# Attention of a two-layer block: exponential two query tiles ahead, projections in even and values in odd steps, probability and value products as three rounded products

## The chip, the cores and the metric

The kernel runs on one core of one Trainium2 chip. The metric is device time in microseconds (us), the median of several executions. One execution was also recorded by the hardware profiler; its trace has every instruction with its start and its duration.

The engines are named as in the profile: PE multiplies matrices (PEld is its weight loading), DVE is the vector engine, ACT the scalar engine, POOL the general-purpose engine, SP issues transfers. PSUM is the memory into which PE writes: eight banks of 512 float32 columns, `ps[:, 0]` to `ps[:, 7]`.

## The reference

Two layers act on x of shape (2, 1024, 256). Layer 0 (a selective state-space scan and routed experts) and the experts of layer 1 are not touched here. The attention of layer 1, for 16 heads, on the normalised x:

```
qs, ksem = x @ wq_sem, x @ wk_sem                       # 64 columns per head
qg, kg   = rope(x @ wq_geo), rope(x @ wk_geo)           # 64 columns per head
v        = x @ wv                                       # 128 columns per head
scores   = g * qs.ksem / 8 + (1 - g) * qg.kg / 8        # g: one gate per head
scores   = where(causal, scores, -1e9)
out      = (softmax(scores) @ v) @ wo                   # summed over heads
```

## The kernel before

Everything is written out by hand: each engine has its own program, in which instructions run in the order written, and semaphores hold an instruction back until another engine has reached a count.

In attention one **iteration** is one head of one batch: 32 of them, in eight groups of four (c = 0 to 3: batch 0 head even, batch 0 head odd, batch 1 head even, batch 1 head odd; `hh` is 0 for the even head). Values are computed for two heads at once, in the even one. One iteration has eight steps, qt = 0 to 7, one for each tile of 128 queries; causality makes step qt work on qt + 1 tiles of keys. In step qt PE does, in this order:

- `transposes(it, qt)` (L906): the qt + 1 blocks of probabilities in `pb` are transposed into banks 4 and 5, in chunks of up to four blocks; a chunk may be written when the chunk two before it has been taken out (semaphore `s_pl`).
- `scores(it, qt + 2)` (L856 to L858, L879): scores of the tile two steps later into banks 0 and 1 or 2 and 3, as three products of rounded parts (the helper `three`), and a bf16 product that adds the causal mask.
- extras: `output(it, g)` (L916), probabilities times values of the query tile pair g into bank 6, plain float32 products; `project_out` (L856 to L858), its result times wo, again into bank 6; `values` and `piece`, the projections of the values and of queries and keys of the next iteration, into bank 7.

A number split by `three` is held as a high part rounded to the type float32r and the rest, also float32r: a·b is taken as high·high + low·high + high·low.

The other engines, for step qt before the change: ACT copies the transposed chunks to `pt` (L985, `probs`), then takes the exponential of tile qt + 1 into `pb` (L998), rounds an output (L1014), and for each piece copies two 32-row blocks of bank 7 (L1005, L1006, `swap`) and rounds the rotated piece (L1010, `rounded`). DVE takes the maximum of tile qt + 1 (L1069), forms the low parts (L1075 of queries and keys, L1089 of the output), multiplies a piece by the cosines (L1081, `turned`), adds the projected output to the result (L1097), copies the values out of bank 7 (L1085), and once per group of four splits the weights of the next two heads (L1110 to L1127). POOL adds the rotation (L1196, L1199).

Two dictionaries place the extras: pieces in steps 2, 3, 5 and 6, values in steps 0, 1, 4 and 7.

Of the kernel before, what the change touches and what calls it, by code (L numbers as in the profile page):

```python
# [16 lines left out]
P = 128  # L17
# [48 lines left out]
def build(nc, x_in, a_log, d_param, xproj, dtproj, dt_bias, w13_0, w2_0,  # L66
          router1, w13_1, w2_1, shared13, shared2, wqk, wv_pairs, wo_h, gate_logit, rope, out):
    ctx = ExitStack()
    with ctx:
# [199 lines left out]
        v = sbo("v", [P, 8, 2 * P])  # L269
        pt = [sbo("pt0", [P, 6, 2 * P]), sbo("pt1", [P, 8, 2 * P])]  # L270
        over.close()
# [80 lines left out]
        s_T = sem("probs_transposed")  # L352
        s_pl = sem("probs_copied")
# [4 lines left out]
        s_a7 = sem("bank7_swapped")  # L358
        s_e7 = sem("bank7_taken")
        s_t2 = sem("rotated")  # L360
# [456 lines left out]

        V01, V23, Q0, K0, V45, Q1, K1_, V67 = range(8)

# [4 lines left out]
        def second_fill(pair, p):  # L824

            return 4 + 12 * pair + 8 + p + 1
        PIECE = {2: 0, 3: 1, 5: 2, 6: 3}
        VALUE = {0: 0, 1: 1, 4: 2, 7: 3}

# [30 lines left out]
        def att_pe(pe):  # L860
# [79 lines left out]
            def body(hp, c, last):  # L940
                it, pair = 4 * hp + c, 2 * hp + c // 2
                b, hh = c // 2, c % 2
                next_b = ((c + 1) % 4) // 2
                for qt in range(8):
                    transposes(it, qt)
                    if qt < 6:
                        scores(it, qt + 2, hh)
                    elif not last:
                        scores(it, qt + 2, 1 - hh)
                    if qt == 0 and not first(it):  # L950
                        if hh == 1:
                            pe.wait_ge(s_e7, value_fill(pair, 3))
                        output(it - 1, 3, 1 - hh)
                    if qt == 1 and not first(it):
                        project_out(it - 1, 3, 1 - hh)
                    if qt in (2, 4, 6):
                        output(it, qt // 2 - 1, hh)
                    if qt in (3, 5, 7):
                        if qt == 3 and b == 0:
                            pe.wait_ge(s_wos, 2 * hp + hh + 1)  # L960
                        project_out(it, qt // 2 - 1, hh)
                    if qt in VALUE and hh == 0:
                        if qt == 0 and b == 0:
                            pe.wait_ge(s_wvs, hp + 1)
                        values(VALUE[qt], b, value_fill(pair, VALUE[qt]))
                    if qt in PIECE and not last:
                        p = PIECE[qt]
                        if qt == 2 and next_b == 0:
                            pe.wait_ge(s_ws, 2 * hp + c // 3 * 2 + (1 - hh) + 1)
                        piece(p, next_b, 1 - hh, piece_fill(pair, hh, p))  # L970
            heads_loop(pe, body)
# [3 lines left out]
        def att_act(act):  # L975

            def probs(it, qt):

                for ci, j0, j1 in chunks(qt):
                    act.wait_ge(s_T, CHUNKS * it + ci + 1)  # L980
                    g = qt // 2
                    if qt % 2 == 0 and j0 == 0:
                        w(act, s_b6, output_fill(it, g - 2) if g >= 2 else output_fill(it - 1, g + 2))
                    cols = slice((qt % 2) * P, (qt % 2 + 1) * P)
                    act.copy(pt[g % 2][:, j0:j1, cols], ps[:, 4 + ci % 2, 0:(j1 - j0) * P].rearrange("p (j q) -> p j q", q=P)).then_inc(s_pl, 1)  # L985

# [36 lines left out]
            act.activation(R1.weight[:, :, K1], R1.logit[:, :, E1], ACT.Exp, scale=-1.0).then_inc(s_w1a, 1)  # L1023
            exp_tile(0, 0, 0)

            def body(hp, c, last):
                it, pair, hh = 4 * hp + c, 2 * hp + c // 2, c % 2
                n0 = 4 * (it + 1)
                for qt in range(8):
                    probs(it, qt)  # L1030
                    if qt < 7 or not last:
                        exp_tile(it, qt + 1, hh)
                    if qt == 0 and not first(it):
                        output(it - 1, 3)
                    if qt in (2, 4, 6):
                        output(it, qt // 2 - 1)
                    if qt in PIECE and not last:
                        p = PIECE[qt]
                        swap(n0 + p, p, piece_fill(pair, hh, p))
                    if qt in (3, 4, 6, 7) and not last:  # L1040
                        p = {3: 0, 4: 1, 6: 2, 7: 3}[qt]
                        rounded(n0 + p, p, 1 - hh)
            heads_loop(act, body)
# [18 lines left out]
        def att_dve(dve):  # L1062

            def max_tile(it, qt, par):
# [17 lines left out]

            def values(m, fill):
# [58 lines left out]
            split_wo(1, 1)  # L1142
            max_tile(0, 0, 0)

            def body(hp, c, last):
# [4 lines left out]
                for qt in range(8):  # L1150
                    if qt < 7 or not last:
                        max_tile(it, qt + 1, hh)
                    if qt == 0 and not first(it):
                        rest(n0 - 1, 3, hh)
                    if qt in (4, 5, 7) and not last:
                        p = {4: 0, 5: 1, 7: 2}[qt]
                        rest(n0 + p, p, 1 - hh)
                    if qt == 0 and not first(it):
                        output(it - 1, 3)
                    if qt == 1 and not first(it):  # L1160
                        add_out(it - 1, 3, prev_b, 1 - hh)
                    if qt in (2, 4, 6):
                        output(it, qt // 2 - 1)
                    if qt in (3, 7):
                        invert(it, qt // 7, hh)
                    if qt in (3, 5, 7):
                        add_out(it, qt // 2 - 1, b, hh)
                    if qt in VALUE and hh == 0:
                        values(VALUE[qt], value_fill(pair, VALUE[qt]))
                    if qt in PIECE and not last:  # L1170
                        p = PIECE[qt]
                        turned(n0 + p, p)
                    if qt == 1 and c == 2 and not last_pair(hp):
                        dve.wait_ge(s_b7, piece_fill(pair - 1, 1, 3))
                        split_qk(2 * hp + 2, 0)
                    if qt == 1 and c == 3 and not last_pair(hp):
                        dve.wait_ge(s_b7, first_fill(pair, V67))
                        split_qk(2 * hp + 3, 1)
                        split_values(hp + 1)
                    if qt == 4 and c == 3 and not last_pair(hp):  # L1180
                        dve.wait_ge(s_b6, project_fill(it - 1, 3))
                        split_wo(2 * hp + 2, 0)
                    if qt == 4 and c == 0 and not first(it):
                        dve.wait_ge(s_b6, project_fill(it - 1, 3))
                        split_wo(2 * hp + 1, 1)
# [589 lines left out]
```

## Time and profile before

| | |
|---|---|
| median of 3 runs | 1939.61 us (1938.34 to 1941.7) |
| profiled execution: its own time | 1932.8 us |
| profiled execution: span of its instructions | 1931.2 us |
| attention: first exponential to last output rest | 443.2 to 1496.9 us |
| PE busy | 1739.7 us, 90% of the span |
| DVE busy | 1135.7 us, 59% |
| ACT busy | 1025.4 us, 53% |
| POOL busy | 804.0 us, 42% |

Busy time is the union of an engine's instructions. A matmul's record reaches past the start of the next one, since matmuls are pipelined and their ends are modelled; what a matmul costs PE is the distance from its start to the next start. "Idle before" in a row is the time from the modelled end of the previous instruction, so a true gap on PE is longer than the idle time shown.

### The profile page before, as it was taken

To read this page: it belongs to the slowest core of one execution; us is meant where nothing else is said; L and a number is where in the kernel's file an instruction comes from. 1 tells how busy PE (TensorE), PEld (TensorE's weight loads), DVE (VectorE), ACT (ScalarE), POOL (GpSimd) and SP (SyncE) were. 2 spreads that over 40 slices of the span, in tenths; PEclk is the share of its full clock that TensorE was granted. 3 is DMA by queue.
4 is the path that set the end of the run, shared out by engine and by line. 5 is a ranking of instruction groups with operands and counts; after the bars stand their busy time and mean duration, and the time that the engine had idled before them with its cause. 6 is when DMAs were issued, how large, how long until landed. Compare 5 with 4: busy or idle time off the path is not lost.

```text
span 1931.2 us, 34013 instructions
## 1 busy us (share of the span) xinstructions
PE 1739.7 (90%) x9530; PEld 1380.0 (71%) x9530; DVE 1135.7 (59%) x2173; ACT 1025.4 (53%) x2244; POOL 804.0 (42%) x788
## 2 busy tenths in 40 slices
PE   6399989338999999999999999999999899999998
PEld 2265657327878878888888788788888577777787
DVE  4799953685655555555655555555555343433487
ACT  4599923014656656565656566565655344444322
POOL 1489941423344434344444444343442233222274
PEclk9699999568999999999999999999999899999999
DMA  4752249200000000000000000000100899999733
GB/s 140 284 195 98 103 146 281 89 0 17 20 20 6 21 20 6 25 14 13 26 11 19 20 6 19 20 6 25 39 12 17 268 319 322 321 316 312 224 110 96
DMA packets 100409, 193.36 MB, mean 100 GB/s; under 512 B 15460, under 2 KB 59748, under 8 KB 97748
## 3 DMA queue, kind: packets, MB, share of 16 engines
q1 hardware_dynamic: 58836, 108.76, 17.9%
q0 software_dynamic: 17152, 47.67, 7.6%
q10 hardware_dynamic: 24336, 35.98, 5.5%
q8 instruction: 30, 0.49, 0.1%
q14 instruction: 55, 0.45, 0.1%
HBM read 140.84 MB, written 51.51 MB: 100 GB/s over the span
## 4 chain that ended last, share of the span: by engine, by line
PE 75%; DVE 8%; issue 6%; ACT 5%; DMA 2%; POOL 1%; ACTq 1%; SPq 0%; DVEq 0%; POOLq 0%
PE ps L916 12%; PE ps L856 9%; PE ps L582 9%; PE ps L858 9%; PE ps L857 9%; PE ps L599 6%; PE ps L1662 5%; PE ps L906 5%; PE ps L1656 3%; PE ps L573 2%; PE ps L590 2%; DVE negmax L1069 1%; ACT pb L998 1%; ACT sw L1006 1%; ACTq L501 1%
## 5 line engine op out<-in xcount | busy, mean ns | idle before, releaser
L1196 POOL TENSOR_TENSOR sw<-sw,rope_t 64x512 f32<-64x512 f32 x128 | 164.1, 1282 | 594.8 <-ACT sw L1006 594.8
L916 PE MATMUL ps<-pt,v 128*128 128x256 f32 (+1 forms) x1280 | 278.9, 365 | 8.0 <-DVE v L1085 7.0
L998 ACT ACTIVATE pb<-ps,negmax 128x128 f32<-128x128 f32 (+7 forms) x256 | 190.5, 744 | 146.6 <-DVE negmax L1069 146.6
L916 PEld LDWEIGHTS ps<-pt,v 128*128 128x128 f32 x1280 | 234.5, 191 | 36.9 <-issue 7.1
L985 ACT COPY pt<-ps 128x512 f32<-128x512 f32 (+3 forms) x384 | 171.3, 481 | 84.8 <-PE ps L906 70.6
L906 PE MATMUL ps<-ident,pb 128*128 128x128 f32 x1152 | 173.0, 277 | 46.1 <-ACT pb L998 44.8
L550 POOL DMA_DIRECT2D w2r<-in_w x148 | 77.2, 522 | 319.3 <-PE ps L599 274.1
L1199 POOL TENSOR_TENSOR t<-t,sw 64x512 f32<-64x512 f32 x128 | 185.6, 1450 | 32.7 <-POOL sw L1196 16.0
L906 PEld LDWEIGHTS ps<-ident,pb 128*128 128x128 f32 x1152 | 132.4, 141 | 85.5 <-ACT pb L998 33.1
L1069 DVE TENSOR_REDUCE negmax<-ps 128x1 f32<-128x128 f32 (+7 forms) x256 | 191.4, 748 | 0.0
L1081 DVE TENSOR_TENSOR t<-ps,rope_t 128x512 f32<-128x512 f32 x128 | 88.6, 692 | 172.6 <-ACT sw L1006 172.5
L633 DVE SCALAR_TENSOR_TENSOR ga<-th,ps 128x176 f32<-128x176 f32 x148 | 50.1, 338 | 227.5 <-ACT th L614 227.5
L1089 DVE TENSOR_TENSOR otl<-ps,otr 128x256 fp32r<-128x256 f32 x128 | 54.3, 424 | 201.5 <-ACT otr L1014 201.5
L582 PE MATMUL ps<-w13r,xt 128*128 128x352 f32 x496 | 169.4, 464 | 0.0
L1347 POOL TENSOR_TENSOR hc<-state,crow 128x1024 f32<-128x1024 f32 x64 | 151.3, 2377 | 36.1 <-DVE state L1445 30.2
L856 PE MATMUL ps<-qkr 128*128 128x512 f32 (+3 forms) x384 | 152.0, 396 | 10.9 <-DVE slot L459 10.9
L599 PE MATMUL ps<-w2r,ht 88*128 88x256 f32 x592 | 153.9, 383 | 3.9 <-DMA w2r<-in_w 3.9
L1445 DVE TENSOR_TENSOR_SCAN state<-decay,ps 128x1024 f32<-128x1024 f32 x64 | 145.1, 2280 | 11.0 <-PE ps L1656 9.5
L1097 DVE SCALAR_TENSOR_TENSOR xr<-ps,rinv,xr 128x256 f32<-128x256 f32 x256 | 112.1, 480 | 39.0 <-PE ps L858 36.9
L858 PE MATMUL ps<-qkl,qkr 128*128 128x512 f32 (+3 forms) x384 | 133.5, 348 | 0.0
L857 PE MATMUL ps<-qkr,qkl 128*128 128x512 f32 (+3 forms) x384 | 133.5, 348 | 0.0
L856 PE MATMUL ps<-xnr,wr 128*128 128x512 f32 x256 | 109.7, 429 | 16.0 <-DVE t L1081 16.0
(206 smaller groups left out, 4055.5 us busy)
## 6 DMA issues: line engine op xcount, KB each, us to landing
w13r<-in_w SPq DMA_DIRECT2D x124, 352.0 KB, 5.5
w2r<-in_w POOLq DMA_DIRECT2D x148, 176.0 KB, 5.7
result<-yy ACTq DMA_DIRECT2D x148, 128.0 KB, 4.8
crow<-c_rows SPq DMA_DIRECT2D x32, 512.0 KB, 3.5
t<-sorted SPq DMA_DIRECT2D x124, 128.0 KB, 5.2
sorted<-zeros ACTq DMA_DIRECT2D x15, 1024.0 KB, 16.9
hc<-in_w SPq DMA_DIRECT2D x24, 352.0 KB, 4.9
wraw<-in_wqk SPq DMA_DIRECT2D x16, 256.0 KB, 2.7
```

What stands on the lines that cost most here:

```text
L582: last = pe.matmul(ps[:, GU_BANK[b % 2], 0:2 * INNER], r.xt[:, b % 2, c * P:(c + 1) * P], r.w13[:, b, c], start=c == 0, stop=c == DC - 1)
L599: last = pe.matmul(ps[:, DN_BANK[b % 2], 0:D], r.ht[:, b % 2, c], r.w2[:, b, c], start=c == 0, stop=c == 1)
L856: pe.matmul(out_ap, a_r, b_r, start=start, stop=False)
L857: pe.matmul(out_ap, a_l, b_r, start=False, stop=False)
L858: return pe.matmul(out_ap, a_r, b_l, start=False, stop=stop)
L906: last = pe.transpose(ps[:, 4 + ci % 2, (j - j0) * P:(j - j0 + 1) * P], pb[:, qt % 2, j * P:(j + 1) * P], ident[:])
L916: last = pe.matmul(ps[:, 6, c0:2 * P], v[:, j, hd], pt[g % 2][:, j, c0:2 * P], start=j == 0, stop=j == 2 * g + 1)
L985: act.copy(pt[g % 2][:, j0:j1, cols], ps[:, 4 + ci % 2, 0:(j1 - j0) * P].rearrange("p (j q) -> p j q", q=P)).then_inc(s_pl, 1)
L998: act.activation(pb[:, qt % 2, 0:cols], ps[:, bank:bank + 2, :].rearrange("p a n -> p (a n)")[:, 0:cols], ACT.Exp, bias=negmax[:, par, qn: ...
L1069: dve.tensor_reduce(negmax[:, par, qn:qn + 1], ps[:, bank:bank + 2, :].rearrange("p a n -> p (a n)")[:, 0:cols], AX.X, ALU.max, negate=Tru ...
L1196: g.tensor_tensor(sw[64:128, p % 2, :], sw[64:128, p % 2, :], rope_t[64:128, 1, (p // 2) * 512:(p // 2 + 1) * 512], ALU.mult).then_inc(s_t ...
L1199: g.tensor_tensor(t1[64:128, p % 2, :], t1[64:128, p % 2, :], sw[64:128, p % 2, :], ALU.add).then_inc(s_rot, 1)
```

## The change

In attention:

- Probabilities are no longer one float32 tile. ACT copies each transposed chunk to `ptr` in float32r (semaphore `s_pr`), and DVE then subtracts it from the chunk in PSUM to make `ptl` (`s_pl`, which PE waits for). The values are treated likewise: ACT copies bank 7 to `vr`, DVE makes `vl`, and only then is bank 7 free.
- `output` uses `three` on these parts in place of one float32 product.
- ACT takes the exponential of tile qt + 2 in step qt (before: qt + 1), and DVE the maximum of tile qt + 2. Two tiles are done ahead of the loop.
- Pieces stand in the even steps, ahead of `output`; values stand in the odd steps of the even head, behind `project_out`.
- The order on ACT and DVE in each step is written anew, and the splits of weights on DVE are moved to other steps.

```diff
-                    last = pe.matmul(ps[:, 6, c0:2 * P], v[:, j, hd], pt[g % 2][:, j, c0:2 * P], start=j == 0, stop=j == 2 * g + 1)
+                    last = three(pe, ps[:, 6, c0:2 * P], vr[:, j, hd], vl[:, j, hd], ptr[g % 2][:, j, c0:2 * P], ptl[g % 2][:, j, c0:2 * P],
+                                 j == 0, j == 2 * g + 1)
...
 (PE, in step qt, behind transposes and scores)
-                    if qt == 0 and not first(it):
...
-                        piece(p, next_b, 1 - hh, piece_fill(pair, hh, p))
+                    if qt % 2 == 0:
+                        p, g = qt // 2, qt // 2 - 1
+                        if not last:
+                            if p == 0 and next_b == 0:
+                                pe.wait_ge(s_ws, 2 * hp + c // 3 * 2 + (1 - hh) + 1)
+                            piece(p, next_b, 1 - hh, piece_fill(pair, hh, p))
+                        if g >= 0:
+                            output(it, g, hh)
+                        elif not first(it):
+                            if hh == 1:
+                                pe.wait_ge(s_e7, value_fill(pair, 3))
+                            output(it - 1, 3, 1 - hh)
+                    else:
+                        g = qt // 2 - 1
+                        if g >= 0:
...
+                            project_out(it, g, hh)
+                        elif not first(it):
+                            project_out(it - 1, 3, 1 - hh)
+                        if hh == 0:
+                            m = qt // 2
...
+                            values(m, b, value_fill(pair, m))
...
 (ACT)
-                    act.copy(pt[g % 2][:, j0:j1, cols], ps[:, 4 + ci % 2, 0:(j1 - j0) * P].rearrange("p (j q) -> p j q", q=P)).then_inc(s_pl, 1)
+                    act.copy(ptr[g % 2][:, j0:j1, cols], ps[:, 4 + ci % 2, 0:(j1 - j0) * P].rearrange("p (j q) -> p j q", q=P)).then_inc(s_pr, 1)
+            def values(m, fill):
+                act.wait_ge(s_b7, fill)
+                act.copy(vr[:, 2 * m:2 * m + 2, :].rearrange("p i d -> p (i d)"), ps[:, 7, :]).then_inc(s_vr, 1)
...
                 for qt in range(8):
                     probs(it, qt)
+                    if qt % 2 == 0:
+                        p = qt // 2
+                        if qt > 0 and not last:
+                            rounded(n0 + p - 1, p - 1, 1 - hh)
+                        elif qt == 0 and not first(it):
+                            rounded(4 * it + 3, 3, hh)
+                        if qt == 6 and not last:
+                            exp_tile(it, 8, hh)
+                        if not last:
+                            swap(n0 + p, p, piece_fill(pair, hh, p))
+                        if qt == 2:
+                            take_output(qt)
+                        if qt < 6:
+                            exp_tile(it, qt + 2, hh)
+                        if qt != 2:
+                            take_output(qt)
+                    else:
+                        if qt < 6 or not last:
+                            exp_tile(it, qt + 2, hh)
+                        if hh == 0:
+                            values(qt // 2, value_fill(pair, qt // 2))
...
 (DVE)
+            def probs(it, qt):
+                for ci, j0, j1 in chunks(qt):
+                    dve.wait_ge(s_pr, CHUNKS * it + ci + 1)
+                    g = qt // 2
+                    o = (slice(None), slice(j0, j1), slice((qt % 2) * P, (qt % 2 + 1) * P))
+                    dve.tensor_tensor(ptl[g % 2][o], ps[:, 4 + ci % 2, 0:(j1 - j0) * P].rearrange("p (j q) -> p j q", q=P),
+                                      ptr[g % 2][o].bitcast(F32), ALU.subtract).then_inc(s_pl, 1)
...
-                dve.wait_ge(s_b7, fill)
-                dve.tensor_copy(v[:, 2 * m:2 * m + 2, :].rearrange("p i d -> p (i d)"), ps[:, 7, :]).then_inc(s_e7, 1)
+                dve.wait_ge(s_vr, n)
+                o = vr[:, 2 * m:2 * m + 2, :].rearrange("p i d -> p (i d)")
+                dve.tensor_tensor(vl[:, 2 * m:2 * m + 2, :].rearrange("p i d -> p (i d)"), ps[:, 7, :], o.bitcast(F32), ALU.subtract).then_inc(s_e7, 1)
...
                 for qt in range(8):
+                    probs(it, qt)
+                    if qt < 6 or not last:
+                        max_tile(it, qt + 2, hh)
+                    if qt % 2 == 0:
...
+                            rest(n0 + p - 1, p - 1, 1 - hh)
...
+                            turned(n0 + p, p)
...
+                            output(it, qt // 2 - 1)
...
+                    else:
+                        if qt in (3, 7):
+                            invert(it, qt // 7, hh)
+                        if qt > 1:
+                            add_out(it, qt // 2 - 1, b, hh)
+                        elif not first(it):
+                            add_out(it - 1, 3, prev_b, 1 - hh)
+                        if hh == 0:
+                            values(qt // 2, 4 * pair + qt // 2 + 1)
```

## Rows read from the trace of the kernel before

**Rows 1.** Window of four iterations: length, busy time of each engine, granted clock

```profile
898.00:1031.00 133.00, 126.75 (x772) 108.40 (x771) 76.20 (x143) 80.14 (x177) 56.39 (x55) 1.00 0.05 16
```

**Rows 2.** Chain that ended last: start, length; the same product four iterations apart

```profile
666.38 2.44 PE ps L916 x12
...
799.01 2.44 PE ps L916 x12
```

**Rows 3.** Timeline of PE: start, length, line, what, [idle before]

```profile
971.50 0.33 PE L906 MATMUL ps<-ident,pb 128*128 128x128 f32 x1 [1.37 <-ACT pb L998]
...
977.10 0.38 PE L906 MATMUL ps<-ident,pb 128*128 128x128 f32 x2
...
978.07 0.36 PE L856 MATMUL ps<-wor,otr 128*128 128x256 f32 x1
978.27 0.28 PE L857 MATMUL ps<-wor,otl 128*128 128x256 f32 x1
...
978.86 0.28 PE L856 MATMUL ps<-wvr,xnr 128*128 128x256 f32 x1
...
981.50 0.27 PE L858 MATMUL ps<-qkl,qkr 128*128 128x128 f32 x1
981.61 0.23 PE L879 MATMUL ps<-maskb,ident_b 128*128 128x128 bf16 x1
981.68 0.87 PE L916 MATMUL ps<-pt,v 128*128 128x256 f32 x4
982.31 0.48 PE L856 MATMUL ps<-xnr,wr 128*128 128x512 f32 x1
...
983.78 0.60 PE L906 MATMUL ps<-ident,pb 128*128 128x128 f32 x4
...
985.31 0.36 PE L856 MATMUL ps<-wor,otr 128*128 128x256 f32 x1
...
997.01 0.93 PE L906 MATMUL ps<-ident,pb 128*128 128x128 f32 x7
...
998.13 2.60 PE L916 MATMUL ps<-pt,v 128*128 128x256 f32 x12
1000.48 0.48 PE L856 MATMUL ps<-xnr,wr 128*128 128x512 f32 x1
```

**Rows 4.** Timeline of PE, a later stretch of the same pair of iterations

```profile
1005.65 0.27 PE L906 MATMUL ps<-ident,pb 128*128 128x128 f32 x1
...
1006.29 0.23 PE L879 MATMUL ps<-maskb,ident_b 128*128 128x128 bf16 x1
1006.98 3.50 PE L916 MATMUL ps<-pt,v 128*128 128x256 f32 x16 [0.46 <-DVE v L1085]
...
1037.02 0.33 PE L906 MATMUL ps<-ident,pb 128*128 128x128 f32 x1 [1.37 <-ACT pb L998]
```

**Rows 5.** Single lines of DVE: count, shortest/median/longest ns

```profile
L1075 DVE TENSOR_TENSOR qkl<-t,qkr x128: 675/685/1764, 413.6 to 1469.6; 128x512 fp32r<-128x512 f32 x128
...
L1081 DVE TENSOR_TENSOR t<-ps,rope_t x128: 685/692/695, 404.1 to 1465.8; 128x512 f32<-128x512 f32 x128
...
L1089 DVE TENSOR_TENSOR otl<-ps,otr x128: 409/425/427, 453.5 to 1496.9; 128x256 fp32r<-128x256 f32 x128
```

**Rows 6.** Groups by line and form on ACT, 690 to 1460 us: count, busy us, mean ns

```profile
L985 ACT COPY pt<-ps 128x512 f32<-128x512 f32 x140 | 79.7, 586 | 8.0 <-PE ps L906 5.8
...
L1005 ACT COPY sw<-ps 32x512 f32<-32x512 f32 x94 | 54.3, 578 | 57.1 <-PE ps L858 54.5
...
L998 ACT ACTIVATE pb<-ps,negmax 128x896 f32<-128x896 f32 x24 | 24.3, 1012 | 11.3 <-DVE negmax L1069 11.3
```

**Rows 7.** Timeline of DVE and ACT: when each starts on what PE has finished

```profile
977.30 0.69 DVE L1085 COPY v<-ps 128x512 f32<-128x512 f32 x1 [0.61 <-PE ps L858]
...
1006.17 0.68 DVE L1085 COPY v<-ps 128x512 f32<-128x512 f32 x1
...
1010.53 0.37 ACT L1014 CAST otr<-ps 128x256 fp32r<-128x256 f32 x1 [2.74 <-PE ps L916]
```

More of the change, by code:

```diff
@@ L352, in build @@
         s_T = sem("probs_transposed")
-        s_pl = sem("probs_copied")
+        s_pr = sem("probs_rounded")
+        s_pl = sem("probs_split")
         s_b6 = sem("bank6_filled")
@@ L816, in project_fill @@
             return 8 * it + 2 * g + 2
-        V01, V23, Q0, K0, V45, Q1, K1_, V67 = range(8)
+        Q0, V01, K0, V23, Q1, V45, K1_, V67 = range(8)
         def first_fill(pair, n):
@@ L949, in body @@
                         scores(it, qt + 2, 1 - hh)
-                    if qt == 0 and not first(it):
[L951 to L969, printed above, removed]
-                        piece(p, next_b, 1 - hh, piece_fill(pair, hh, p))
+                    if qt % 2 == 0:
[13 more added lines that the diff above has]
+                        if g >= 0:
+                            if g == 0 and b == 0:
+                                pe.wait_ge(s_wos, 2 * hp + hh + 1)
+                            project_out(it, g, hh)
[3 more added lines that the diff above has]
+                            m = qt // 2
+                            if m == 0 and b == 0:
+                                pe.wait_ge(s_wvs, hp + 1)
+                            values(m, b, value_fill(pair, m))
@@ L1024, in att_act @@
             exp_tile(0, 0, 0)
+            exp_tile(0, 1, 0)
             def body(hp, c, last):
@@ L1028, in body, with take_output @@
                 n0 = 4 * (it + 1)
+                def take_output(qt):
+                    if qt > 0:
+                        output(it, qt // 2 - 1)
+                    elif not first(it):
+                        output(it - 1, 3)
                 for qt in range(8):
                     probs(it, qt)
[L1031 to L1042, printed above, removed]
+                    if qt % 2 == 0:
[19 more added lines that the diff above has]
+                            values(qt // 2, value_fill(pair, qt // 2))
             heads_loop(act, body)
@@ L1150, in body @@
                 for qt in range(8):
[L1151 to L1172, printed above, removed]
@@ L1173, in body @@
-                    if qt == 1 and c == 2 and not last_pair(hp):
+                    probs(it, qt)
+                    if qt < 6 or not last:
+                        max_tile(it, qt + 2, hh)
+                    if qt % 2 == 0:
+                        p = qt // 2
+                        if qt > 0 and not last:
+                            rest(n0 + p - 1, p - 1, 1 - hh)
+                        elif qt == 0 and not first(it):
+                            rest(4 * it + 3, 3, hh)
+                        if not last:
+                            turned(n0 + p, p)
+                        if qt > 0:
+                            output(it, qt // 2 - 1)
+                        elif not first(it):
+                            output(it - 1, 3)
+                    else:
[3 more added lines that the diff above has]
+                            add_out(it, qt // 2 - 1, b, hh)
+                        elif not first(it):
+                            add_out(it - 1, 3, prev_b, 1 - hh)
+                        if hh == 0:
+                            values(qt // 2, 4 * pair + qt // 2 + 1)
@@ L1174, in body @@
+                    if qt == 3 and c == 2 and not last_pair(hp):
                         dve.wait_ge(s_b7, piece_fill(pair - 1, 1, 3))
@@ L1178, in body @@
                         split_qk(2 * hp + 3, 1)
+                    if qt == 3 and c == 3 and not last_pair(hp):
+                        dve.wait_ge(s_b7, first_fill(pair, V67))
                         split_values(hp + 1)
-                    if qt == 4 and c == 3 and not last_pair(hp):
+                    if qt == 5 and c == 3 and not last_pair(hp):
                         dve.wait_ge(s_b6, project_fill(it - 1, 3))
                         split_wo(2 * hp + 2, 0)
-                    if qt == 4 and c == 0 and not first(it):
+                    if qt == 3 and c == 0 and not first(it):
                         dve.wait_ge(s_b6, project_fill(it - 1, 3))
```

12 lines of the change are left out of this document (7 added, 5 removed).

## The prediction

> **What bounds the kernel now.** I read the page's engine table and slices first: PE is the busiest engine, and attention is the long stretch at 90% and more, at full clock. In the window view, four iterations take 133.0 us, with PE busy for 126.75 [rows 1]; DVE and ACT are busy for 57% and 60%. So PE's own work sets most of the time, and the rest is what it waits for: 133.0 - 126.75 = 6.25 us by modelled ends. A record of 0.28 us is followed by the next start after 0.12 [rows 3], so each true gap is 0.16 longer; with some 15 gaps in four iterations that makes 8.6, or **4.3 us of waiting per pair of iterations**. The timeline shows the largest: 1.53 us at step 0 of the even head (0.64 behind values in the odd head's step 0), where the exponential of the next tile was late [rows 3, 4]. The pair from 971.50 to 1037.02 takes 65.5 us [rows 3, 4]; the chain gives 799.01 - 666.38 = 132.6 us for four iterations [rows 2], so the other pair, in which DVE also splits weights, takes 67.1. Mean pair: 66.3, and 16 pairs make the stage. I work per pair.
>
> **PE's work.** A float32 product of a 128x256 block is two instructions. Twelve instructions (ten of 256 columns, two of 128) last 1000.48 - 998.13 = 2.35 us, four (two and two) 982.31 - 981.68 = 0.63 [rows 3]; so one of 256 columns costs 0.215 and one of 128 costs 0.10. A head has 32 and 8: 7.68 us. Rounded products with a weight load each, as in the projection, step by (978.86 - 978.27) / 5 = 0.118 at 256 columns, and by 0.11 at 128 (981.50 to 981.61) [rows 3]. The new output has 48 and 12: 6.98. That is -0.70 per head, -1.40 per pair. A rounded product that follows another type costs 0.20 in place of 0.118 [rows 3]; before, four pieces and two values projections per pair stood behind a float32 output, now all eight pieces stand behind the bf16 mask: two times 0.08 more. **Work: -1.24 per pair.** Transposes, scores, pieces and projections keep their cost.
>
> The bounds: if the new shape went at the projection's first-product cost throughout (0.20), the output would cost 0.08 x 60 = 4.8 more per head, and the change would lose much; the projection has the same operand shapes and alternating weights, so I take 0.118.
>
> **DVE and ACT.** Twelve subtractions per head are new on DVE: 6 of 512 columns, 2 each of 384, 256 and 128. The nearest rows are L1081 (bank and SBUF, 512 columns, 0.692) and L1089 (256 columns, 0.425) [rows 5]; interpolated, 6 x 0.69 + 2 x 0.56 + 2 x 0.425 + 2 x 0.29 = 6.7 us. With DVE's 76.2 / 4 = 19.05 [rows 1] that is 25.8 of some 33 per head: 78%, no bound by itself. A values copy becomes a subtraction of the same length. ACT gets four values copies per pair at 0.59 [rows 6]: 20.0 + 1.2 = 21.2 per head, 64%.
>
> L1075, with both operands in SBUF, takes 0.675 to 1.764 us, while L1081 and L1089, with one operand in PSUM, never stray by more than 0.02 [rows 5]. The Trainium skill (SBUF — State Buffer, "SBUF: two separate sides") says that a VectorE operation with two SBUF inputs and a GpSimd one exclude each other for a whole instruction, and the rows agree; the subtractions read one operand from PSUM, so by that rule they stay at 0.69. If they strayed like L1075's longest, the 0.69s would be 1.76.
>
> **What goes.** The exponential two tiles ahead is done a whole step before PE asks for it: the waits of transposes for L998 should go entirely, and with them those behind the splits, since a step of slack is longer than a split. I take away the 4.3.
>
> **What comes.** Handover times: PE's end to the next engine's start 0.20 (977.10 to 977.30), DVE's end to PE's start 0.13 (1006.85 to 1006.98) [rows 3, 4, 7].
>
> (a) Values to piece. Bank 7 is now free only after an ACT copy (0.59) and a DVE subtraction (0.69): 0.20 + 0.59 + 0.03 + 0.69 + 0.13 = 1.64 us after PE's last values product, where before it was one copy. Next come transposes and scores, then the piece that waits. At the odd head's step 0 they cover 1006.29 - 1005.65, and 0.05 for the mask, 0.69 [rows 4]: wait 0.95. At the even head's step 6, 998.13 - 997.01 = 1.12 [rows 3]: wait 0.5, and ACT is late there, since the 1.0 us exponential of the last tile [rows 6] stands ahead of the values copy and itself waits for a maximum behind two subtractions: 0.9. At steps 2 and 4 the cover lies around the 1.53 of step 3 (983.78 to 985.31 [rows 3]), a little below 1.64 or a little above with ACT late: 0.2 each.
>
> (b) Output to projection. Rounding on ACT 0.37 and the rest on DVE 0.425 [rows 5, 7] with handovers: 0.2 + 0.37 + 0.03 + 0.425 + 0.13 = 1.15 us. At step 1 the cover is 978.07 - 977.10 = 0.97 [rows 3]: wait 0.2, in both heads. In step 2 ACT has the piece's two copies (2 x 0.58 [rows 6]) ahead of the rounding and DVE the rotation (0.69) behind them, while the output is only 0.7 us long: the rest is ready 1.95 after the output, against a cover of 1.53: 0.4, in both heads. In step 6 of the odd head ACT's queue from the last exponential on (two chunk copies, a rounding, the next exponential, two swap copies, the output's rounding) ends later than PE by some 0.7.
>
> Sum: 0.95 + 0.9 + 0.4 + 0.4 + 0.8 + 0.7 = 4.15; with 0.2 for what a split of weights on DVE still delays, **4.35 per pair come**.
>
> **Sum.** -1.24 - 4.3 + 4.35 = -1.19 per pair, times 16 = **-19 us**: the new waits take all that the old ones gave, and what is left is the shorter output. The profiled execution has 1932.8; 1931.2 of it is the span, and the median of the runs is 6.8 above it. So 1914 profiled, and 1939.6 - 19 = **1921 us** for the median. Bounds of the new waits: if ACT and DVE are always ready, 0.95 + 0.5 + 0.4 = 1.85, say 2.2 with the 0.2s of the handovers; if each head has one more ACT exponential of 1.1 in the way, 4.4 + 2.2 = 6.6.
>
> **The rivals.**
>
> *ACT and DVE keep up (0.16).* The share of 64% on ACT speaks for it, the bursts in even steps against it. New waits 2.2: (-1.24 - 4.3 + 2.2) x 16 = -53, so 1886.
>
> *The new chains cancel the gain (0.13).* New waits near 5.5: within 4 us of 1940. For it: every chain from PE to PE now has two engines in a row, against one for the old values copy.
>
> *The order on ACT decides, and it is slower (0.22).* In even steps ACT does chunk copies, a rounding, swap copies, an exponential and the output's rounding in that order, and the chunk copies that free banks 4 and 5 stand behind the exponential, which waits for DVE's maximum, which stands behind DVE's subtractions. If one 1.1 us exponential per head is met on the path, waits are 6.6: (-1.24 - 4.3 + 6.6) x 16 = +17, so 1957; it decides from new waits of 5.8 on. For it: before, DVE's part in freeing a chunk was none, and now PE waits for DVE's count too; against it, each chunk has a bank of its own and a step of time before it is wanted again. The Trainium skill (TensorE: Matmul & The Clock Gate, "Architectural detail") says that ACT and DVE take their instructions strictly in order; that rule is this rival's ground, and the trace agrees: the records of both stand in the order written.
>
> *The change does not do what it says (0.02)*: rounded products at 0.20, by the bound above 0.08 x 60 x 32 = 154 on top of the forecast; 2075.
>
> **How the numbers follow.** My forecast, a gain of 4 to 40 us, has 0.47, with a range of its own from 1900 to 1935. Faster by over 0.2% (3.9 us, about what a measurement of this kernel tells from no change) is 0.47 + 0.16 = 0.63; same 0.13; slower 0.24. The range: 1885 leaves a twentieth below, 1946 some 0.13 above.
>
> **What would show it.** Right: L916's records gone, with rounded products of the output stepping by 0.118, and no wait of transposes for L998. In their place waits of pieces (PE for the DVE values subtraction) of about 1 us at the odd head's step 0 and 0.9 at the even head's step 6, and waits of projections for the output's rest; DVE near 78% in the stage; four iterations in 127 to 131 us, at full clock. Wrong: steps of 0.2 in the output; transposes that wait for the probabilities' subtraction (rival three); PE idle under 1.5 us per iteration pair (rival one); subtractions longer than 0.7.

## The result, and the profile after

The changed kernel takes 1966.03 us (median of 10 runs, 1958.76 to 1974.52), the kernel before 1939.32 in the same series: ratio 1.0135, 95% interval 1.0109 to 1.0161. It is **slower by 26 us**. The forecast was 1921, with a range up to 1946; both the sign and the range missed. The profiled execution took 1965.5 us.

The page of the changed kernel: engines, the granted TensorE clock in 40 slices, and the queues that load program code (packets, MB, share of time).

```profile
PE 1734.5 (88%) x10170; PEld 1404.9 (72%) x10170; DVE 1306.5 (67%) x2557; ACT 1039.5 (53%) x2308; POOL 778.3 (40%) x788
...
PEclk9699999569999999999989999899999899999999
...
q8 instruction: 82, 1.34, 0.3%
q14 instruction: 83, 0.68, 0.1%
```

The two queue lines of the kernel before:

```profile
q8 instruction: 30, 0.49, 0.1%
q14 instruction: 55, 0.45, 0.1%
```

PE is busy for less time than before (1734.5 against 1739.7 us) and yet the span is 33 us longer. Two lines were not in the sum: the granted clock is at 8 tenths in two slices in the middle of the attention (982 to 1031 and 1227 to 1277 us), where the kernel before shows 9 throughout, and q8 loads 82 packets of code where it loaded 30. The waits of PE in the changed kernel, 690 to 1460 us (total, times, longest):

```profile
PE ps L858 <- DVE otl L1126: 20.1, 39, 0.9
PE ps L858 <- DVE vl L1122: 18.9, 27, 1.0
PE ps L908 <- issue: 15.1, 5, 3.2
PE ps L860 <- issue: 10.1, 5, 2.4
```

The first two are the waits that were forecast: projections for the output's rest, pieces for the values' rest. No transposes wait for L1005, the exponential. The last two lines are new: five times each, PE stood still and waited for nothing that the profile can name (that is what "issue" means). The timeline of PE at one of the five (start, length, line, what, [idle before]):

```profile
981.78 0.28 PE L860 MATMUL ps<-wol,otr 128*128 128x256 f32 x1
985.03 0.47 PE L908 MATMUL ps<-ident,pb 128*128 128x128 f32 x1 [2.98 <-issue]
985.16 0.67 PE L858 MATMUL ps<-qkr 128*128 128x384 f32 x1
985.62 0.52 PE L859 MATMUL ps<-qkr,qkl 128*128 128x384 f32 x1
988.01 0.48 PE L860 MATMUL ps<-qkl,qkr 128*128 128x384 f32 x1 [1.86 <-issue]
...
988.95 0.63 PE L859 MATMUL ps<-xnr,wl 128*128 128x512 f32 x1
989.38 0.63 PE L860 MATMUL ps<-xnl,wr 128*128 128x512 f32 x1
...
993.79 0.28 PE L859 MATMUL ps<-ptr,vl 128*128 128x256 f32 x1
993.91 0.28 PE L860 MATMUL ps<-ptl,vr 128*128 128x256 f32 x1
```

This is step 0 of the first iteration of a group of four: the place where PE's loop jumps back. PE stops 3.0 us before the first transpose, does one transpose and two products, and stops again for 1.9 us in the middle of a score whose operands are all there. Behind that, a rounded product of 512 columns steps by 0.43 us (988.95 to 989.38), where it took 0.24 elsewhere; from 993.8 on, 256 columns step by 0.12 again. Windows of the changed kernel (length, busy times, granted clock, transfers) show the clock of these stretches beside the rest of a group:

```profile
983.20:994.00 10.80, 7.11 (x26) 6.07 (x27) 2.48 (x5) 2.61 (x6) 3.74 (x5) 0.53 0.10 31
857.00:983.00 126.00, 117.73 (x811) 104.85 (x809) 95.32 (x185) 78.40 (x178) 48.19 (x49) 1.00 0.05 16
```

Here the clock falls during the first stop: in 985.00 to 986.20 us the granted clock is 0.50, its lower level of 1.2 GHz, and it stays there until 993.6. And code is loaded in the middle of the stage: in the group of 984 to 1122 us the changed kernel's queues show

```profile
q8 instruction: 10, 0.16, 0.5%
q14 instruction: 8, 0.07, 0.2%
```

ten packets of 16 KB on q8 in a turn of the loop; around the jump, from 980 to 990 us, there are four. The kernel before shows no line of q8 between 708 and 1260 us; its code, once loaded, stayed. One turn of PE's loop had 768 matmuls, each with a weight load; it now has 848.

The new subtractions, and L1111, the low parts of queries and keys (count, shortest/median/longest ns), answer to [rows 5]:

```profile
L1105 DVE TENSOR_TENSOR ptl<-ps,ptr x384: 278/616/694, 446.7 to 1520.2; 128x512 fp32r<-128x512 f32 x128, 128x128 fp32r<-128x128 f32 x32, 128x384 fp32r<-128x384 f32 x32
...
L1111 DVE TENSOR_TENSOR qkl<-t,qkr x128: 680/682/1606, 415.7 to 1498.0; 128x512 fp32r<-128x512 f32 x128
```

### The profile page after: what moved, and what is told of

Same layout as the page of the kernel before. It is cut to its first block, busy times and chain, and to the rows that moved or that the text cites. A ratio compares the mean times of both kernels' runs of the same rounds, so it can differ in the third digit from the quotient of the medians.

```text
span 1963.9 us, 36054 instructions
## 1 busy us (share of the span) xinstructions
PE 1734.5 (88%) x10170; PEld 1404.9 (72%) x10170; DVE 1306.5 (67%) x2557; ACT 1039.5 (53%) x2308; POOL 778.3 (40%) x788
## 4 chain that ended last, share of the span: by engine, by line
PE 60%; DVE 16%; issue 9%; ACT 9%; DMA 3%; ACTq 1%; POOL 1%; DVEq 0%; SPq 0%; POOLq 0%
PE ps L858 10%; PE ps L586 9%; PE ps L860 9%; PE ps L859 9%; PE ps L603 6%; PE ps L1704 5%; DVE negmax L1096 4%; DVE ptl L1105 3%; PE ps L1698 3%; ACT pb L1005 2%; PE ps L908 2%; PE ps L577 2%; PE ps L594 2%; DVE vl L1122 2%; ACT ptr L992 2%
## 5 line engine op out<-in xcount | busy, mean ns | idle before, releaser
L1005 ACT ACTIVATE pb<-ps,negmax 128x128 f32<-128x128 f32 (+7 forms) x256 | 190.3, 743 | 227.0 <-DVE negmax L1096 225.8
L1105 DVE TENSOR_TENSOR ptl<-ps,ptr 128x512 fp32r<-128x512 f32 (+3 forms) x384 | 200.8, 551 | 55.7 <-ACT ptr L992 54.6
L1241 POOL TENSOR_TENSOR t<-t,sw 64x512 f32<-64x512 f32 x128 | 165.6, 1294 | 48.0 <-DVE t L1117 31.8
L859 PE MATMUL ps<-ptr,vl 128*128 128x256 f32 (+1 forms) x640 | 182.9, 286 | 0.0
L860 PE MATMUL ps<-ptl,vr 128*128 128x256 f32 (+1 forms) x640 | 182.0, 284 | 0.0
L992 ACT CAST ptr<-ps 128x512 fp32r<-128x512 f32 (+3 forms) x384 | 172.3, 487 | 14.2 <-PE ps L908 12.6
L858 PE MATMUL ps<-ptr,vr 128*128 128x256 f32 (+1 forms) x640 | 175.9, 275 | 3.6 <-DVE xr L1134 2.8
L858 PE MATMUL ps<-xnr,wr 128*128 128x512 f32 x256 | 118.4, 463 | 44.3 <-DVE vl L1122 27.2
L1012 ACT COPY sw<-ps 32x512 f32<-32x512 f32 x128 | 74.2, 579 | 148.2 <-PE ps L860 145.6
L908 PEld LDWEIGHTS ps<-ident,pb 128*128 128x128 f32 x1152 | 127.8, 141 | 24.1 <-issue 16.2
```

Of the source, the lines that this page charges most:

```text
L858: pe.matmul(out_ap, a_r, b_r, start=start, stop=False)
L859: pe.matmul(out_ap, a_l, b_r, start=False, stop=False)
L860: return pe.matmul(out_ap, a_r, b_l, start=False, stop=stop)
L908: last = pe.transpose(ps[:, 4 + ci % 2, (j - j0) * P:(j - j0 + 1) * P], pb[:, qt % 2, j * P:(j + 1) * P], ident[:])
L992: act.copy(ptr[g % 2][:, j0:j1, cols], ps[:, 4 + ci % 2, 0:(j1 - j0) * P].rearrange("p (j q) -> p j q", q=P)).then_inc(s_pr, 1)
L1005: act.activation(pb[:, qt % 2, 0:cols], ps[:, bank:bank + 2, :].rearrange("p a n -> p (a n)")[:, 0:cols], ACT.Exp, bias=negmax[:, par, qn: ...
```

## The experiments

Theory F (fetch): PE's loop is now longer than what stays loaded, and is fetched again at each of its five jumps back. Theory C (chains): the loss is the new waits over two engines. All ratios are to the kernel before on the same chip in the same series; its median there was 1938.03 for the first four, 1939.81 for the next four, 1937.76 for the last three.

**First four: where the 26 us come from**

*e1, PE's program straight.* The groups of four are written out one behind the other for PE alone.

```diff
-            with eng.Fori(1, PAIRS_H - 1) as hp:
-                four(hp, False)
+            for hp in range(1, PAIRS_H - 1):      # PE only
+                four(hp, False)
```

> The changed kernel, with PE's program of the attention written out straight in place of a loop over groups of four iterations (the other engines keep their loops). Theory F (fetch): the loss comes from five jumps back of PE's loop, each of which leaves PE without instructions for 3.2 and 2.0 us and then at half clock for 5.3 us, about 7.7 us in all; so 5 x 7.7 = 38 us go: 1926 to 1932 us, ratio to before 0.993 to 0.997, no wait of PE put down to issue above 1 us, and four iterations in 129 to 131 us throughout. Theory C (chains): the loss is the new chains over two engines, ACT then DVE, and PE's gaps at the jumps only stand in place of waits for them: 1960 to 1970 us, ratio 1.010 to 1.016.

1930.72 us, ratio 0.9978 (0.9958 to 0.9998). By the medians that is 35 us less than the changed kernel with its loop, by the two ratios to before 30, for the same instructions. Its waits of PE, 690 to 1460 us, and a window of one group:

```profile
PE ps L862 <- DVE otl L1130: 25.7, 45, 1.6
PE ps L862 <- DVE vl L1126: 20.4, 29, 1.0
```

```profile
853.20:984.60 131.40, 123.01 (x849) 109.86 (x849) 97.89 (x190) 81.31 (x185) 52.51 (x55) 1.00 0.05 17
```

PE's waits put down to issue are gone, the clock is 1.00 throughout, and a group takes 131.4 us. In the changed kernel it takes 137.9 from jump to jump, in the mean of four (first transposes at 709.29 and 1260.97): 6.5 us per jump, 33 for five. q8 loads code here too (66 packets in all), but without a stop: what costs is the jump, not the loading. F, with the time in its range and the ratio just above it.

*e2, the same for the kernel before.*

> The kernel before, with PE's program of the attention written out straight as well. Theory F: its loop showed no fetch of PE's instructions after the first turn and no gap at the jumps, so writing it out changes nothing: ratio 0.998 to 1.002. If a jump cost something in any loop: ratio below 0.995.

1933.9 us, 0.9975 (0.996 to 0.9991): a small gain of some 5 us, a little more than expected. It does not touch the argument: the straight form is worth 30 to 35 us where code is fetched at the jumps and 5 where it is not. The two runs also show whose code q8 carries: only PE's program was rewritten, and q8 went from 82 to 66 packets and from 30 to 61, while q14 stayed at 83 and at 55.

*e3, the order alone.* The changed order, exponential two tiles ahead, with one float32 part as before.

```diff
-                    last = three(pe, ps[:, 6, c0:2 * P], vr[:, j, hd], vl[:, j, hd], ptr[g % 2][:, j, c0:2 * P], ptl[g % 2][:, j, c0:2 * P],
-                                 j == 0, j == 2 * g + 1)
+                    last = pe.matmul(ps[:, 6, c0:2 * P], v[:, j, hd], pt[g % 2][:, j, c0:2 * P], start=j == 0, stop=j == 2 * g + 1)
...
-                    probs(it, qt)                 # DVE: subtractions; ACT's copy now signals s_pl
```

> The changed kernel with its order of steps, but with probabilities and values as one float32 part and the output as one float32 product again (ACT copies the chunks, DVE copies the values, no subtractions). PE's loop has as many instructions as before. Theory F: no gaps at the jumps. PE's work per pair of iterations is that of before plus 0.16 us, and of the new waits those with two engines in a row shrink: from 4.35 to some 1.9 per pair, against 4.3 before: -2.2 x 16 = -36 us, about 1904 us, ratio 0.978 to 0.988; then the order is worth more than the products in parts. Theory C gives no less, since all chains are short again. If the order gives nothing by itself: ratio 0.998 or more.

**1882.04 us, 0.9701 (0.9678 to 0.9724): faster than both kernels**, and by more than was expected. PE in 700 to 1240 us, its waits and the window:

```profile
PE ps L856 <- DVE otl L1107: 1.7, 9, 0.2
```

```profile
700.00:1240.00 540.00, 536.82 (x3328) 472.21 (x3327) 329.14 (x611) 333.87 (x758) 225.72 (x232) 1.00 0.05 17
```

PE is busy for 536.82 of 540 us. The waits of before are gone and nothing has come in their place; I had left 1.9 us per pair, and find 1.7 + 9 x 0.16 = 3.1 in some eight pairs, 0.4 per pair. So the order was right, and the products in parts, for all that they are shorter on PE, cost 49 us (e1 against e3, by the medians) before any jump of PE is counted.

*e4, two of the three products.* The length of the loop as before, everything else as changed.

```diff
-                    last = three(pe, ps[:, 6, c0:2 * P], vr..., vl..., ptr..., ptl..., ...)
+                    pe.matmul(o, vr[:, j, hd], ptr[g % 2][:, j, c0:2 * P], start=j == 0, stop=False)
+                    last = pe.matmul(o, vr[:, j, hd], ptl[g % 2][:, j, c0:2 * P], start=False, stop=j == 2 * g + 1)
```

> The changed kernel with its loop, but the output leaves out one of its three products (low part of the values times high part of the probabilities), so that PE's loop has as many matmuls as before the change, 80 fewer per turn. It computes a less exact output. Theory F: the length of the loop decides, so the gaps of 3.2 and 2.0 us at the jumps and the fetches of PE's instructions in the middle of the stage are gone, and four iterations take 123 to 127 us (80 x 0.118 = 9.4 us less work than the written-out form, of which later waits take a part). Theory C: gaps at the jumps stay as they are, about 137.6 - 9.4 = 128 us or more.

1905.33 us, 0.9827 (0.98 to 0.9854). PE's waits, 700 to 1240 us, and its code queue over the whole execution:

```profile
PE ps L858 <- DVE otl L1127: 38.1, 38, 2.1
PE ps L858 <- DVE vl L1123: 15.6, 21, 1.1
```

```profile
q8 instruction: 30, 0.49, 0.1%
```

With 768 matmuls per turn the stops at the jumps are gone, and q8 is back at 30: the length of the loop decides. The time missed what F expected of it: four iterations take 128.1 us in the mean, not 123 to 127, and by time alone theory C would do as well; the stops decide. PE has some 9.4 us less work per group than e1, 75 in all, and the kernel is only 25 faster; 38.1 us of waits for the output's rest stand in the window. Most of what PE was spared comes back as waits for DVE.

**Next four: what the products in parts cost**

*e5, one tile ahead.* As e3, with maximum and exponential of tile qt + 1 in step qt.

```diff
-                        exp_tile(it, qt + 2, hh)     # and max_tile(it, qt + 2, hh) on DVE
+                        exp_tile(it, qt + 1, hh)     # and max_tile(it, qt + 1, hh) on DVE
```

> As the kernel of the order alone (float32 output, pieces in even and values in odd steps, 1882 us), but with maximum and exponential one tile ahead as before the change. Theory X: the second tile ahead is what removes the waits of the transposes for the exponential; without it they come back, 3 to 4 us per pair of iterations, and the time is 1925 to 1945 us, ratio 0.993 to 1.003. Theory Y: the even placing of pieces and values does it, as no step is short any more; then 1880 to 1895 us, ratio 0.97 to 0.978.

1917.74 us, 0.9897 (0.9853 to 0.994): between the two, nearer to X. In 700 to 1240 us the transposes wait again:

```profile
PE ps L906 <- ACT pb L1002: 9.8, 24, 0.8
```

The second tile ahead is worth 0.9897 - 0.9701, about 38 us; the other 20 are left for the even placement, the moved splits and the rest of the new order, which were not taken apart.

*e6, values freed early.* ACT copies bank 7 to a tile in SBUF and so frees it; DVE rounds and subtracts there. PE's program is straight, as in e1.

```diff
-                act.copy(vr[:, 2 * m:2 * m + 2, :].rearrange("p i d -> p (i d)"), ps[:, 7, :]).then_inc(s_vr, 1)
+                act.copy(vf[:, 0], ps[:, 7, :]).then_inc(s_e7, 1)
...
+                dve.tensor_copy(o, vf[:, 0]).then_inc(s_vc, 1)
```

> As the changed kernel with PE's program straight (1931 us), but bank 7 is free after one ACT copy of the values to SBUF; DVE rounds and subtracts from there, 0.42 us more per copy on DVE. Theory V: the chain values, ACT, DVE, piece costs 2.25 us per pair as predicted, and more than the output's chain; without it 1890 to 1905 us, ratio 0.975 to 0.983, and no wait of pieces for DVE's values subtraction. Theory D: what costs is that DVE is late with everything, since the twelve subtractions per head stand ahead of all else; the waits then move to the output's rest, and the time stays at 1920 to 1935 us.

1929.22 us, 0.9961 (0.9937 to 0.9985): as e1, and in theory D's range. PE's waits, 700 to 1240 us:

```profile
PE ps L864 <- DVE otl L1137: 29.9, 38, 3.1
PE ps L864 <- ACT vf L1030: 2.5, 8, 0.4
```

In the same window e1 had 20.2 for the output's rest and 14.2 for the values. The waits for the values went, and those for the output's rest took their place. But DVE's added work is only a part of the reason. ACT's program still loops, and it too stops at its jump; with this edit it stops there a second time (waits of ACT, 690 to 1460 us), and PE's longest waits stand behind these stops:

```profile
ACT ptr L1000 <- issue: 11.7, 5, 2.6
ACT sw L1020 <- issue: 7.5, 5, 1.9
```

```profile
974.15 0.39 PE L864 MATMUL ps<-wor,otr 128*128 128x256 f32 x1 [2.32 <-DVE otl L1137]
```

From 700 to 1240 us the five waits at ACT's jumps sum to 11.9 us here and to 4.8 in e1, so they are 7.1 of the 9.7 us by which the waits for the output's rest grew. Without these 7.1 the time would be some 1922 us, an estimate: still in D's range and above V's, but most of the growth is not DVE's work.

*e7, no subtractions.* As e1, without DVE's twelve subtractions per head: the low parts of the probabilities stay zero, so PE does the same products on less exact operands.

```diff
-                    probs(it, qt)                    # DVE
...
+            for k in range(2):
+                dve.memset(ptl[k][:].bitcast(F32), 0.0)
```

> As the changed kernel with PE's program straight (1931 us), but DVE's twelve subtractions of the probabilities per head are left out: the low parts are zero once and for all, so the output is less exact; PE does the same products, and a chunk is free after ACT's copy. Theory D: DVE's lateness is the cost, and without the subtractions only the bare handovers of the values remain (about 1.6 us per pair): 1865 to 1885 us, ratio 0.963 to 0.973, below the kernel of the order alone since the products are 1.4 us per pair shorter. Theory V: the values' chain is the larger part; only some 1.5 us per pair go, 1900 to 1912 us.

1887.95 us, 0.9753 (0.9723 to 0.9783): 43 less than e1, three above theory D's range and far from V's. The waits, 700 to 1240 us:

```profile
PE ps L862 <- DVE vl L1117: 10.5, 18, 0.8
PE ps L862 <- DVE otl L1121: 1.8, 10, 0.2
```

Those for the output's rest have all but gone, and those for the values have shrunk from 14.2 to 10.5, though neither chain was touched. So most of the 49 us are the subtractions; by these waits they cost through making DVE late with other work.

*e8, the order alone, straight.*

> As the kernel of the order alone (1882 us), with PE's program straight. Its loop is as long as before the change and showed no fetch of PE's instructions in the middle of the stage. Theory F: the loop costs nothing but the jump, 0 to 5 us as in the kernel before: 1877 to 1884 us, ratio 0.967 to 0.972. If straight code helped by itself, as much as the 35 us that it gave the changed kernel: below 1860.

1883.64 us, 0.971 (0.9666 to 0.9754), as with the loop. Straight code gives much only where the loop does not stay loaded.

**Last three: the same theories in other kernels**

*e9, a long loop.* e3 with PE's loop over two groups per turn: a body twice as long, two jumps back.

```diff
-            with eng.Fori(1, PAIRS_H - 1) as hp:
-                four(hp, False)
+            with eng.Fori(0, (PAIRS_H - 2) // 2) as j:
+                four(2 * j + 1, False)
+                four(2 * j + 2, False)
```

> The kernel of the order alone (1882 us with its loop, 1884 straight), with PE's loop turning three times over two groups of four iterations each in place of six times over one: the same instructions in the same order, a body twice as long, two jumps back. Theory F: a body longer than what stays loaded is fetched again at each jump, with gaps of PE put down to issue and half clock behind them, some 7 us each as in the changed kernel: 1894 to 1902 us, ratio 0.976 to 0.981. If it was something in the changed kernel's code and not the length of the loop: as before, 1880 to 1886 us, and no gap.

1892.45 us, 0.9763 (0.9725 to 0.9802), some 10 us above e3. Its waits of PE in 440 to 1450 us and its code queue:

```profile
PE ps L911 <- issue: 5.6, 2, 2.9
```

```profile
q8 instruction: 67, 1.10, 0.3%
```

Two stops at the two jumps, and 67 packets in place of 30, in a kernel that has none of the products in parts. The time is just below what was expected and the ratio just inside: there is one stop per jump here, not two, and the granted clock falls behind the first alone (0.50 in 826 to 828 us; 1.00 behind the stop before 1078.49). Stops and slow stretch come to some 7 of the 10 us, an estimate from these rows. The interval overlaps that of e8, so for this kernel the stops are shown by the trace more firmly than by the time.

*e10, maximum first.* As e1, on DVE the maximum ahead of the subtractions.

```diff
-                    probs(it, qt)
                     if qt < 6 or not last:
                         max_tile(it, qt + 2, hh)
+                    probs(it, qt)
```

> The changed kernel with PE's program straight (1931 us), with DVE taking the maximum of tile qt + 2 ahead of the subtractions of step qt. Theory A: the new waits are long because the exponential, and with it everything behind it on ACT, waits for a maximum that stands behind two subtractions; then the waits for the output's rest and the values shrink by some 2 us per pair: 1895 to 1910 us, ratio 0.977 to 0.985. Theory D: what counts is the sum of DVE's work ahead of an output's or a values' rest, whichever order it has: 1925 to 1937 us, ratio 0.993 to 0.999.

1922.47 us, 0.9937 (0.9914 to 0.996): between the two ranges of times, with the ratio inside D's. The traced execution took 1935.87 us, the longest of the ten, so its waits are not those of the median. In 700 to 1240 us the waits for the output's rest fall to 4.2, but the transposes now wait for the subtractions:

```profile
PE ps L912 <- DVE ptl L1109: 11.6, 10, 1.2
PE ps L862 <- DVE vl L1126: 8.7, 16, 0.8
PE ps L862 <- DVE otl L1130: 4.2, 16, 0.4
```

*e11, e6 and e10 together.*

> As the kernel with the values freed early (1929 us), with the maximum ahead of the subtractions as well. Theory A: both chains are shorter, 1880 to 1900 us, ratio 0.969 to 0.98, a candidate to beat the order alone. Theory D: 1920 to 1935 us.

1909.93 us, 0.9859 (0.9823 to 0.9895): again between, and ACT's second stop of e6 is in it too. Of the orders tried with all three products and all subtractions it is the best, still 28 us above the order alone.

## Why the prediction was wrong

**The step that failed** is the sum. Its first term, "Work: -1.24 per pair", charged the eighty added products of a turn with the time that PE needs for them and with nothing else. They also lengthen PE's loop from 768 matmuls to 848, a cost that the sum put at nothing without a reason, and the loop then no longer stays loaded: five jumps, each with two stops and a stretch at the lower clock, 30 to 35 us (changed kernel against e1; e4 and e9 show that length and jump together do it). The Trainium skill (Runtime: NRT & Kernel Launch, "Instruction fetch mechanics") says that an engine holds a limited stretch of its program, refilled in blocks of 16 KiB, and that a branch taken to code outside it waits for a fetch. The packets of 16 KB and PE's stops at the jumps agree, and so does straight code, which is fetched without a stop.

Where the limit lies could not be read from the kernel before, but that there might be one could. Its q8 line is absent in the middle of the stage, so the loop stayed loaded, and the diff adds a tenth to that loop. And ACT already stops at its own jump in the kernel before, put down to issue, five times (690 to 1460 us):

```profile
ACT pt L985 <- issue: 11.1, 5, 2.3
```

**Of the other steps:**

- *PE's work* held: the output's products step by 0.12 (993.79 to 993.91), and e1's group, 131.4 - 123.0 = 8.4 us idle by modelled ends plus 13 gaps of 0.16, leaves 60.5 us of work per pair; before it was 66.3 - 4.3 = 62.0. That is a fall of 1.5 against the 1.24 of the sum.
- *Durations on DVE and ACT* held: DVE is at 97.89 / 131.4 = 74% in e1, against 78%, and no subtraction took more than 0.694 us, while L1111, with two operands in SBUF, reached 1.606.
- *What goes* held: no transposes wait for the exponential, and e3 shows the 4.3 us per pair gone with little in their place.
- *What comes* was named rightly and sized a fifth too small: 10.5 / 2 = 5.2 us per pair in e1 against 4.35. The chain from values to pieces came to (3.5 + 5 x 0.16) / 2 = 2.15 per pair, where 2.25 was forecast; the chain from the output to its projection is the one that was too small, some 3.1 against 1.9 with 0.2 for the splits. Idle times in the same window of e1, by modelled ends (0.16 less than the true gap):

```profile
866.95 0.50 PE L862 MATMUL ps<-xnr,wr 128*128 128x512 f32 x1 [0.94 <-DVE vl L1126]
...
875.63 0.50 PE L862 MATMUL ps<-xnr,wr 128*128 128x512 f32 x1 [0.69 <-DVE vl L1126]
...
902.73 0.39 PE L862 MATMUL ps<-wor,otr 128*128 128x256 f32 x1 [0.90 <-DVE otl L1130]
...
927.57 0.39 PE L862 MATMUL ps<-wor,otr 128*128 128x256 f32 x1 [0.59 <-DVE otl L1130]
...
960.86 0.39 PE L862 MATMUL ps<-wor,otr 128*128 128x256 f32 x1 [0.62 <-DVE otl L1130]
...
976.68 0.39 PE L862 MATMUL ps<-wor,otr 128*128 128x256 f32 x1 [0.95 <-DVE otl L1130]
```

The first is step 6 of the even head (0.9 was forecast), the second step 0 of the odd head (0.95), the third its step 7 (0.7). The last three were not forecast. Two are step 5 in the pair in which DVE splits weights, for which the sum had 0.2 in all. The split makes DVE late with L1115, the low parts of queries and keys, whose operands both lie in SBUF. L1115 then meets POOL's rotation and takes 1.54 us in place of 0.68, the straying that the prediction had read from [rows 5] for L1075; the output's rest stands behind it:

```profile
924.76 1.28 POOL L1242 TENSOR_TENSOR sw<-sw,rope_t 64x512 f32<-64x512 f32 x1 [5.66 <-ACT sw L1017]
925.04 1.54 DVE L1115 TENSOR_TENSOR qkl<-t,qkr 128x512 fp32r<-128x512 f32 x1
927.11 0.41 DVE L1130 TENSOR_TENSOR otl<-ps,otr 128x256 fp32r<-128x256 f32 x1
```

The last one, step 1 of a group's first iteration, stands behind the stop of ACT at its own jump:

```profile
973.24 0.27 ACT L996 CAST ptr<-ps 128x128 fp32r<-128x128 f32 x1 [2.40 <-issue]
```

With 0.16 for each gap, these three are 2.6 us per group, 1.3 per pair. What the prediction had worked out step by step came to the other 3.9, against 4.15. That agrees as a total and not term by term: the 0.2 for step 1 of each head came only where ACT had stopped, and step 7 of the odd head has 1.06 (0.90 and 0.16) for 0.7.

Together: 1966 - 1921 = 45 us. The jumps are 33 of it by the length of a group, the new waits (5.2 - 4.35) x 16 = 14, less 4 for work that fell more: 43, as near as these figures allow. Without PE's jumps the kernel takes 1931 us, which lies in the forecast's own range; but the prediction was for the kernel with them.

**The rivals.** The kernel is slower, but not as the slower rival had it, so that rival's chance of 0.22 is borne out in its sign by luck: transposes that wait for the subtractions do not appear in the changed kernel, and only e10 and e11, which put the maximum first, have them to any extent. The rival that the new chains cancel the gain, with waits near 5.5, is close to e1's 5.2; it too left out the jumps. "ACT and DVE keep up" failed at DVE: at 74% it is late where it counts, and e4 shows that what PE saves comes back as waits. Whether DVE's order or its load does it stays open: taking the subtractions out (e7) gave 43 us, putting them behind the maximum (e10) 8. Which of DVE's instructions ahead of an output's rest costs most was not taken apart further.

## What to carry to other kernels

Before adding instructions to a loop, count what the longest program has per turn and look at the code queue in the middle of the loop: no packets there means that the loop stays loaded, and a longer one may not. Look at every engine that loops for stops at the jump that are put down to issue. A change of two parts should be timed part by part: here the order alone gives 3% (1882 us), and the products in parts, in this loop, take back more than that: most of it with work on an engine whose results others wait for, the rest with the loop's length. An engine at three quarters of its time need not have room to spare when its program runs in order and its results stand in every chain.

## What the runs showed of the hardware

- A loop of PE with 768 matmuls and their weight loads per turn stayed loaded (no packet on q8 for 550 us); one with 848 took ten packets of 16 KB per turn, and stopped PE for 3.0 and 1.9 us at the jump. Where between the two the limit lies was not tried.
- At the jump before 985.03 products ran at half their rate (0.43 us at 512 columns, 0.21 at 256) until 993.6, 5.6 us after work had resumed at 988.0, and the granted clock was 0.50: the stop is paid again by the lower clock. In e9, of two stops of 2.8 us the clock fell behind one.
- Straight code of the same length was loaded by the same queue (66 packets against 82) without a stop.
- ACT stopped at its own loop's jump as well, some 2.2 us in the kernel before, where PE's loop stayed loaded, and a second time (1.3 to 1.9 us) in e6. What in ACT's program makes it stop was not tested.
- A subtraction with both operands in SBUF (L1115) took 1.54 us at 925.04, where it met POOL's rotation, and 0.68 in the median; no subtraction of the probabilities or values, with one operand in PSUM, took more than 0.694.
